# Two head pairs' levels in separate banks and buffers, and new orders, in a gated delta-rule layer on eight cores

## The edit

Scaled keys and queries (`kq`) have three buffers, decays (`a`), `r_q`, `t_q` and `aq_q` two each. The levels of odd pairs work in bank 7, those of even pairs in bank 5; the output product, which had bank 7, takes one of the three banks of the projections in turn. The level semaphores are split by the pair's parity, and each wait on an earlier pair's buffer goes one pair further back. `o_w` has 6 buffers in place of 8. ScalarE has one-element activations (`ask_softplus`, `ask_silu`, one of each per pair) that make it load a function's table. The lists of TensorE, VectorE, ScalarE and GpSimd are in new orders; TensorE's is given in part below.

```diff
-LEVEL_BANK, SCAN_BANK, OUT_BANK = 5, 6, 7
+LEVEL_BANKS, SCAN_BANK = (5, 7), 6
...
+    def of_level(name, per_pair, g, n):
+
+        return sem[f"{name}{g % 2}"], per_pair * (g // 2) + n
...
             def scale_own_keys(g):
-                kq_heads, a_heads = by_head(kq[g % 2][:, :]), by_head(a_s[:, :])
-                wait(pool, sem["o_ready"], g - 1)
-                wait(pool, sem["p1_ready"], KH * (g - 1))
+                kq_heads, a_heads = by_head(kq[g % 3][:, :]), by_head(a_s[g % 2][:, :])
+                wait(pool, sem["o_ready"], g - 2)
+                wait(pool, sem["p1_ready"], KH * (g - 2))
...
             def x_product(g, l):
 
-                pe.wait_ge(sem["at_ready"], ATS * g + l + 1)
-                pe.wait_ge(sem["t_ready"], SMALL * g + l)
+                pe.wait_ge(*of_level("at_ready", ATS, g, l + 1))
+                pe.wait_ge(*of_level("t_ready", SMALL, g, l))
                 if l == 1:
-                    wait(pe, sem["r_half"], PAIR * g)
-                    pe.wait_ge(sem["f_low_copied"], 1)
-                t = in_blocks(t_q)
+                    wait(pe, sem["r_half"], PAIR * (g - 1))
+                    pe.wait_ge(sem["g_low_copied" if g % 2 else "f_low_copied"], 1)
+                t = in_blocks(t_q[g % 2])
...
             def out_product(g):
-                wait(pe, sem["acc_added"], PAIR * g)
                 pe.wait_ge(sem["ot_gated"], g + 1)
                 pe.wait_ge(sem[f"c_rows_loaded{g}"], 16)
+                fin_p = pj_at["out", g] = take_pj("acc_added", PAIR * (g + 1))
...
-            low_rank_b()
+            low_rank_f()
             low_rank_g()
-            low_rank_f()
...
+            def ask_table(function):
+
+                wait(act, sem["table_asked"], len(asked))
+                if not asked:
+                    act.wait_ge(sem["filled"], 3)
+                act.activation(sb["asked"][:, :], ones[:, 0:1], function).then_inc(sem["table_asked"], 1)
+                asked.append(function)
...
             def decay(g, e):
-                if g:
-                    act.wait_ge(sem["kq_scaled"], LEVELS * (g - 1) + 1)
-                    act.wait_ge(sem["k_scaled"], LEVELS * (g - 1) + 1)
-                    act.wait_ge(sem["joined"], LEVELS * (g - 1) + 1)
+                if g > 1:
+                    act.wait_ge(*of_level("kq_scaled", LEVELS, g - 2, 1))
+                    act.wait_ge(*of_level("k_scaled", LEVELS, g - 2, 1))
+                    act.wait_ge(*of_level("joined", LEVELS, g - 2, 1))
...
             def pair_entries(g):
...
-                wait(dve, sem["r_spread"], g)
-                wait(dve, sem["r_prod"], PRODUCTS * (g - 1) + SMALL)
-                dve.tensor_tensor(r_q[:, :], entries, c_rows[:, :], ALU.mult).then_inc(sem["r_begun"], 1)
+                wait(dve, sem["r_spread"], g - 1)
+                wait(dve, *of_level("r_prod", PRODUCTS, g - 2, SMALL))
+                dve.tensor_tensor(r_q[g % 2], entries, c_rows[:, :], ALU.mult).then_inc(sem["r_begun"], 1)
```

More of the change, by code:

```diff
@@ L67 @@
 ODD = P // 2
+WC_BUFS = 6
 KH = NCH - 1
@@ L633, in take_sc @@
                 if n >= len(SC_BANKS):
[L634 to L635 removed]
+                    for signal, count in sc_free[n - len(SC_BANKS)]:
+                        pe.wait_ge(signal, count)
                 sc_free.append(emptied)
@@ L646, in low_rank_g @@
                 pe.wait_ge(sem["small_w_loaded"], 16)
+                pe.wait_ge(sem["bank_zeroed"], 1)
                 for k in range(KT):
-                    last = pe.matmul(bank(OUT_BANK)[:, 0:P], g_w1[:, k, :], xnT[:, k, OWN:],
+                    last = pe.matmul(level_bank[1][:, 0:P], g_w1[:, k, :], xnT[:, k, OWN:],
                                      start=(k == 0), stop=(k == KT - 1))
@@ L833, in turn_half @@
                     for e in range(PAIR):
-                        last = pe.matmul(half_cols(level_bank, c)[side[e]], key_block(r_t[g % 2], e, c)[first, first],
+                        last = pe.matmul(half_cols(level_bank[g % 2], c)[side[e]], key_block(r_t[g % 2], e, c)[first, first],
                                          ident[first, first], start=True, stop=True)
@@ new lines, in _ @@
+                if i == 8:
+                    project_v(6, 1, 0)
+                if i == 9:
+                    x_product(6, 5)
+                if i == 3:
+                    scores(1, 1)
+                if i == 9:
+                    project_gate(6)
+                if i == 10:
+                    x_half(LAST)
+                    turn_keys(LAST, 0)
+                if i == 8:
+                    project_v(6, 1, 1)
+                if i == 7:
+                    project_g(6, 1)
+                if i == 8:
+                    scores(6, 1)
@@ new lines, in _ @@
+                of_pairs(2, 5, scores, i - 2, 1)
+                if i == 5:
+                    output_sums(1)
+                if i == 10:
+                    output_sums(6)
+                if i == 4:
+                    x_half(1)
+                if i == 9:
+                    r_product(6, 5)
+                if i == 1:
+                    low_rank_b()
+                if i == 8:
+                    project_k(LAST, 0, 0)
+                if i == 4:
+                    output_sums(0)
+                    turn_keys(1, 0)
@@ new lines, in _ @@
+                if i == 9:
+                    turn_v(LAST, 0)
+                if i == 3:
+                    r_product(1, 2)
+                    scores(1, 5)
+                if i == 9:
+                    scan_out(6, 1)
+                if i == 4:
+                    scan_state(1, 2)
+                if i == 1:
+                    project_v(0, 0, 0)
+                if i == 2:
+                    project_q(1)
+                if i == 8:
+                    turn_v(6, 0)
+                if i == 0:
+                    project_k(0, 1, 0)
@@ L1602, in ffn_turned_back @@
                    .then_inc(sem["y_had_copied"], 1)
-            low_b_out()
             decay_scales()
             low_f_out()
-            for i in range(29):
-                if i == 6:
-                    q_tap(0)
+            for i in range(17):
+                if i == 9:
+                    ask_softplus(LAST)
+                if i == 4:
+                    half_scores_out(0)
+                if i == 10:
+                    x_out(6, 4)
+                if i == 11:
+                    blocks_out(LAST)
+                if i == 6:
+                    o_square(1)
+                if i == 4:
+                    blocks_out(0)
+                of_pairs(2, 6, o_square, i - 5)
+                inner_pair(half_scores_out, i - 4)
+                if i == 9:
+                    softplus(LAST, 0)
+                if i == 5:
+                    blocks_out(1)
+                of_pairs(0, 5, x_out, i - 4, 5)
+                if i == 3:
+                    low_b_out()
+                if i == 4:
+                    ask_silu(1)
+                of_pairs(2, 5, blocks_out, i - 4)
+                of_pairs(0, 5, quads_out, i - 4)
+                if i == 11:
+                    x_out(LAST, 5)
+                if i == 4:
+                    gate_tanh(0)
+                if i == 5:
+                    gate_tanh(1)
+                if i == 10:
+                    blocks_out(6)
+                if i == 12:
+                    u_out(LAST, 2)
+                if i == 10:
+                    x_out(6, 5)
+                    quads_out(6)
+                of_pairs(2, 5, turned_half_out, i - 4)
+                if i == 11:
+                    quads_out(LAST)
+                    half_scores_out(LAST)
+                if i == 3:
+                    softplus(1, 0)
+                if i == 0:
+                    ask_softplus(0)
+                if i == 12:
+                    ffn_silu(5)
+                    ffn_silu(6)
+                if i == 2:
+                    decay(0, 0)
+                if i == 10:
+                    gate_tanh(6)
+                    ffn_rotated()
+                of_pairs(2, 5, gate_tanh, i - 4)
+                if i == 2:
+                    k_tap(0, 1)
+                    decay(0, 1)
+                if i == 11:
+                    turned_half_out(LAST)
+                    x_half_out(LAST)
+                if i == 12:
+                    ffn_silu(7)
+                if i == 10:
+                    turned_half_out(6)
+                if i == 9:
+                    softplus(LAST, 1)
+                if i == 5:
+                    turned_half_out(1)
+                if i == 11:
+                    keys_out(LAST, 0)
+                if i == 2:
+                    ask_silu(0)
+                if i == 10:
+                    keys_out(6, 0)
+                if i == 4:
+                    keys_out(0, 0)
+                    turned_half_out(0)
+                of_pairs(2, 6, ask_softplus, i - 2)
+                if i == 4:
+                    x_half_out(0)
+                of_pairs(1, 5, x_half_out, i - 4)
```

(170 more changed lines are left out.)

2290 lines of the change are left out of this document (1028 added, 1262 removed).

## The program it belongs to

```python
def step(S, inp):                       # for each token, 16 heads, Dk = Dv = 128
    q_t, k_t, v_t, g_t, b_t = inp
    S = S * jnp.exp(g_t)[..., None]
    err = v_t - jnp.einsum('bhk,bhkv->bhv', k_t, S)
    S = S + b_t[..., None, None] * (k_t[..., None] * err[..., None, :])
    o_t = jnp.einsum('bhk,bhkv->bhv', q_t, S)
    return (S, o_t)
...
q = _short_conv(x @ q_w, q_conv_w)      # 4 taps, then silu; k and v likewise
gk = -jnp.exp(A_log)[:, None] * jax.nn.softplus(x @ f_w1 @ f_w2 + dt_bias)
beta = jax.nn.sigmoid(x @ b_w)
q = _l2norm(q) * Dk ** (-0.5);  k = _l2norm(k)
o = scan(q, k, v, gk, beta)
gate = x @ g_w1 @ g_w2 + g_b2
o = o * rsqrt(mean(o * o) + EPS_NORM) * o_norm_w * sigmoid(gate)
attn = o.reshape(B, T, H * Dv) @ o_w
...
xn = _layernorm(x)                      # x is [2, 512, 256], float32
out = x + attn(xn) + ffn(xn)            # ffn: Hadamard turn, gate/up 256x1024, silu, Hadamard, down
```

## Where the time went without the edit

| what | before |
|---|---|
| time, median of 3 runs | 423.3 us (421.6 to 424.44) |
| profiled execution, its own time | 414.29 us |
| its span on the slowest core (core 3) | 412.5 us; the others 406.4 to 411.6 |
| busy: TensorE, its weight loads | 342.6 us (83%), 243.2 us (59%) |
| busy: VectorE, ScalarE, GpSimd | 236.6 (57%), 205.1 (50%), 224.7 us (54%) |
| granted TensorE clock, mean of the two dies | 0.914 and 0.925 |

### Its profile

One profiled execution on the slowest core, in us unless ns is written; L12 is line 12 of the kernel. 1 busy time (PEld: TensorE's weight loads), 2 busy tenths in 40 slices (PEclk: granted clock), 3 DMA queues, 4 the chain that ended last, 5 costly groups with the idle time before them and its releaser, 6 DMA issues. The chain is left out here.

```text
span 412.5 us, 19612 instructions; the slowest of 8 cores (406.4 to 412.5 us)
## 1 busy us (share of the span) xinstructions
PE 342.6 (83%) x8520; PEld 243.2 (59%) x8520; DVE 236.6 (57%) x583; ACT 205.1 (50%) x413; POOL 224.7 (54%) x227
## 2 busy tenths in 40 slices
PE   0783878798879988999898999898889897888865
PEld 0631455467546666667566856574567585777653
DVE  4417586736564558767848676768484842522361
ACT  1275573783543726764675456546665623243211
POOL 3213878675634766766875757566555819250000
PEclk9997899998955999999999989998998859965988
DMA  8932000030004000300040004000100000000000
GB/s 213 333 129 65 4 5 5 3 132 3 4 2 132 5 3 3 132 4 5 4 133 4 5 2 134 4 5 3 66 5 3 5 2 3 6 3 2 0 1 14
DMA packets 5413, 16.33 MB, mean 40 GB/s; under 512 B 848, under 2 KB 1744, under 8 KB 4944
## 3 DMA queue, kind: packets, MB, share of 16 engines
q1 hardware_dynamic: 4464, 14.48, 11.0%
q10 hardware_dynamic: 864, 0.60, 0.5%
HBM read 14.94 MB, written 0.13 MB: 37 GB/s over the span
## 5 line engine op out<-in xcount | busy, mean ns | idle before, releaser
L381 POOL TENSOR_TENSOR kq<-kq,level_matrices 128x640 f32<-128x640 f32 x48 | 65.1, 1356 | 39.0 <-PE ps L767 25.6
L394 POOL TENSOR_TENSOR k<-k,level_matrices 128x512 f32<-128x512 f32 x48 | 54.0, 1126 | 50.7 <-PE ps L759 46.9
L1933 DVE SCALAR_TENSOR_TENSOR v<-ps,wb,v 128x511 f32<-128x511 f32 (+2 forms) x48 | 35.6, 741 | 24.9 <-ACT v L1449 24.4
L1924 DVE SCALAR_TENSOR_TENSOR k<-ps,wa,k 128x511 f32<-128x511 f32 (+2 forms) x48 | 34.8, 741 | 9.6 <-ACT k L1443 9.2
L689 PE MATMUL ps<-xnT,wb 128*128 128x512 f32 x64 | 34.2, 622 | 2.8 <-DVE k L1924 1.5
L759 PEld LDWEIGHTS ps<-kq,k 128*32 128x32 f32 x2048 | 21.5, 114 | 24.7 <-issue 12.8
L679 PE MATMUL ps<-xnT,wa 128*128 128x512 f32 x64 | 34.7, 633 | 1.4 <-ACT z L1423 1.4
L819 PE MATMUL ps<-r_q,level_matrices 32*32 32x16 f32 x2048 | 25.1, 180 | 7.5 <-ACT level_matrices L1523 4.5
L1509 ACT ACTIVATE u<-ps 128x256 f32<-128x256 f32 x32 | 12.3, 384 | 37.5 <-PE ps L878 37.2
L759 PE MATMUL ps<-kq,k 128*32 128x16 f32 (+1 forms) x2048 | 25.2, 191 | 6.3 <-POOL kq L381 5.5
L819 PEld LDWEIGHTS ps<-r_q,level_matrices 32*32 32x32 f32 x2048 | 21.1, 105 | 15.5 <-ACT level_matrices L1523 7.3
(11 more groups left out here) (163 smaller groups left out, 803.4 us busy)
## 6 DMA issues: line engine op xcount, KB each, us to landing
wa<-in_rows_a SPq DMA_DIRECT2D x8, 652.0 KB, 6.1
wb<-in_rows_b SPq DMA_DIRECT2D x8, 392.0 KB, 3.5
wc<-in_o_w SPq DMA_DIRECT2D x8, 256.0 KB, 5.0
d<-in_w_gate SPq DMA_DIRECT2D x1, 1024.0 KB, 12.3
d<-in_w_up SPq DMA_DIRECT2D x1, 1024.0 KB, 15.0
w_down<-in_w_down SPq DMA_DIRECT2D x1, 1024.0 KB, 19.3
small<-in_small_w SPq DMA_DIRECT2D x1, 280.0 KB, 5.3
k_hat<-in_x SPq DMA_DIRECT2D x2, 128.0 KB, 3.1
```

What stands on the lines that cost most here:

```text
L381: pool.tensor_tensor(second, second, before(l)[:, :, 0].unsqueeze(2).broadcast_to([P, n, run]), ALU.mult)\
L394: pool.tensor_tensor(first, first, after.unsqueeze(3).broadcast_to([P, PAIR, SEQ >> l, run]), ALU.mult)\
L1924: dve.scalar_tensor_tensor(to, pj_at["k", g, e][:, 0:SEQ - n], wa[g % 2][:, at:at + 1], to, ALU.mult, ALU.add).then_inc(sem[f"k_taps{e}"], 1)
L1933: dve.scalar_tensor_tensor(to, pj_at["v", g, e][:, 0:SEQ - n], wb[g % 2][:, at:at + 1], to, ALU.mult, ALU.add).then_inc(sem[f"v_taps{e}"], 1)
```

## Forecast, written ahead of the run

The prediction took TensorE to bound the kernel, with only its idle time to win. Terms of 10 us (middle), 3 (head) and 5 (tail) made 18 us, halved to 9: 423.3 - 9 = 414 us, between 404 and 424.

## Measured

Faster: a run takes 7.2% less time than it did.

The kernel after takes 388.75 us (median of 5 runs, 386.67 to 393.04), against 423.3 us before (median of 5 runs, 418.92 to 424.44): a ratio of 0.928, with a 95% interval of 0.921 to 0.936. It is 34.6 us faster. The forecast was 414 us, between 404 and 424.

The account below looks back on a forecast made before the run.

Parts of the forecast that it names:

- half of the sum: Whole kernel: a denser TensorE may be granted less clock, so only half of the 18 us was counted, 9 us.
- the sum: Whole kernel: 10 us in the middle, 3 us at the head and 5 us at the tail, 18 us together.
- the middle's term: Between 60 and 340 us: a third of TensorE's idle time, about 3.75 us for each pair, is won, 10 us.
- TensorE bounds the kernel, and only its idle time can be won: Wherever the change acts: TensorE's idle time, about 30 us in the middle, 24 before and 16 behind, is all to win.
- The buffers take GpSimd's wait away, and two level banks with two R and T tiles let independent work stand between a product and its copy: In the middle: GpSimd idle 15.8 us before scaling keys, R weight loads idle 15.5 us, 7.3 for ScalarE's copy.
- Asking for tables ahead and moving the b projection saves 3 us at the head: At the head: early loads of softplus and exponential tables, 1.28 us each, and the b projection moved back save 3 us.
- The last gate and up products and the mixing leave the tail, which gives 5 us: At the tail: sixteen matmuls (1.91 us) and the mixing move from behind the last scan into its gaps, saving 5 us.
- The slow side, 429 us: Clock lower by 0.03 stretches the middle's matmuls by 8 us; a late projection bank loses its gain; slower by over 1%: 0.10.

## Review

### Why the prediction was wrong

It said faster, which held, and 414 us, which did not: the kernel took 388.75 us, 34.6 us under the 423.3 of before, and four times the 9 us that were forecast. The main cause of the gain is the new order of the engines' lists: it shortened TensorE's waits, most of all in the middle of the kernel, and with them went time at half clock. With the new orders and the old buffers the kernel took 388.25 us; with the new buffers and the old orders 420.86 us, where the kernel before took 421.11 on the same chip. In both of these tests the output product's bank went with the orders, so its part is not told apart from theirs.

The step that failed is the last one, which took half of the sum off for a lower clock: the clock rose. Beside it the middle's term was too small. Step by step:

- **TensorE bounds the kernel, and only its idle time can be won.** The first half held; the second left out the clock. TensorE ran the same 8,520 matmuls in 326.0 us of busy time on core 3, against 342.6 us.
- **Half of the sum is to be taken off, as a denser TensorE may be granted less clock.** This is the step that failed worst, for its sign. The mean granted clock over all cores of all executions was 0.932 after (five executions), against 0.917 and 0.911 for the kernel before (seven on each of two chips). The time at half clock (a granted clock of 0.50) went from 65.5 to 43.7 us in the mean of the cores read (eight before, four after). In the middle it fell by 21.9 us, which goes with 11.1 us less busy time. The size is less sure than the sign: two more kernels with the new orders, read on eight cores, had 19.2 and 32.4 us at half clock in the middle, against 22.2 after and 44.1 before. The test: in the kernel with the new orders and old buffers TensorE stands idle 3.9 us at one place, and on core 5 its clock then is 0.50 for 15 us in which it is busy for 14.6. Four useless matmuls in that gap kept the clock at 1.00 on seven of eight cores and cut the stretch around it from 45.1 to 40.1 us, though GpSimd, which the next useful product waits for, was no sooner. The Trainium skill, "TensorE: Matmul & The Clock Gate", Part 1, has the rule that would have set the sign: "the default state is throttled, and activity releases the throttle". These traces agree: the filled gap kept the clock, and the first matmuls of 128x512 took 1.06 us each on core 3 before, later ones 0.59 us.
- **A third of the middle's idle time is won, 10 us.** Mis-sized: it was 16.5 us of 33.9, half of it. In the mean of the cores TensorE was idle for 33.9 us from the first pair's scan to the last pair's, and 17.4 after.
- **The buffers take GpSimd's wait away, and two level banks with two R and T tiles let independent work stand between a product and its copy.** In the main not so. The order alone did the second: with the old buffers and one level bank the R products' weight loads waited 2.8 us for ScalarE's copy, as after, where it was 7.3 before. TensorE's list after never puts X or R products of two pairs among each other: pair 7's first X product stands behind pair 6's last R product. GpSimd's idle time before scaling the keys, read as a cost from its 15.8 us, grew to 23.2 us in the kernel with the new orders and old buffers, which took 388.25 us. Nearly all of it was idle time of an engine off the path. Only the third buffer of scaled keys showed, at one place: without it the median of the cores took 382.9 us against 374.4, and the slowest core, which makes the time, no more than usual (389.74 us).
- **Asking for tables ahead and moving the b projection saves 3 us at the head.** Too large: the first scan began only 0.9 us sooner. The first projection did come 4.5 us sooner, but mostly because the b projection (3.6 us on core 3) now stands behind it, where it took 1.85 us at full clock. Up to the first scan TensorE was idle 3.2 us less and busy 2.1 us more, with 26.4 us at half clock against 24.8. The asked tables had no part that the runs show: without them the kernel took 385.5 us, and the first 60 us hold nine table loads before and after.
- **The last gate and up products and the mixing leave the tail, which gives 5 us.** Right in mechanism, 8.1 us in size. With the feed-forward products put late again the end was 8.5 us longer, 6.3 of them between the last scan product and the turn back, for which the sum had 5; the matmuls behind that gap had 6.5 us at half clock against 0.2 and took 2.8 us longer. That part the sum left out.
- **The slow side, 429 us.** Its terms do not give it: 8 us for a lower clock, less the 8 us of head and tail that it leaves standing, come to 423.

So the sum without the halving would have been 18 us. Over the whole span the cores read were 36.7 us shorter: 22.5 us less idle (72.3 less 49.8) and 14.2 us less busy. Counted from the first matmul, the time at half clock fell from 77.1 to 48.8 us; half of these 28.3 us, as an estimate of what that cost, is 14.2, which is what the busy time fell by. Which of the four engines' lists brings the middle's share stays open: it was not tried. That the shorter gaps in the middle are the cause of the higher clock there is argued from the one gap that was tested and from the windows, not shown gap by gap.

### What to carry to other kernels

Where TensorE bounds a kernel and is idle a tenth of its time in many gaps of about 1 us, an idle microsecond taken away in a gap can be worth more than one: here 16.5 us of idle time went with 11.1 us of busy time, by way of the clock. Order is worth trying before memory: put independent work between a product and the copy that it feeds, and look whether a buffer's wait reaches the bounding engine before counting it. With eight cores read the median core as well as the slowest: a gain of 8 us at one place, from the third buffer of scaled keys, vanished here in the slowest core's spread (389.74 against 388.75 us).

### What the runs showed of the hardware

- In the kernel with the new orders and old buffers a gap of 3.9 us on TensorE was followed by 6.8 to 20.5 us at half clock (mean of eight cores 16.6), while TensorE was busy nearly all of that time. One stretch at half clock can thus outlast the gap five times. A long gap is not needed: on core 3 of the kernel after the clock fell for 10.2 us in the same stretch, where the longest gap before it was 0.72 us, and on the three other cores of that die, with a gap of 0.72 or 0.73 us at the same place, it did not.
- A microsecond at half clock did not always cost the same. Over the middle 22 us less of it went with 11.1 us less busy time, a half; in the stretch of the filled gap 14.9 us less of it went with a stretch shorter by 5.0 us, a third. The Trainium skill, "TensorE: Matmul & The Clock Gate", Terms, gives the penalty as about the time throttled times one less the granted share, which is a half here; the first number agrees, the second is less.
- In one execution of the kernel after seven cores took 371.0 to 376.6 us at granted clocks of 0.931 to 0.954, and one took 388.6 us at 0.899, with the same work. In other executions it was another core: the time of the slowest core follows the clock that one core is granted.
